# Attention: the copy of the values, half of the first norm and the turning of the states change place

### What is the reference?

```python
def _L0_gnn_ref(x, adj, Wg0, bg0, Wg1, bg1, Wih, Whh, bih, bhh):
    h = jax.nn.relu(jnp.einsum('ts,bsh->bth', adj, x @ Wg0 + bg0))
    h = jax.nn.relu(jnp.einsum('ts,bsh->bth', adj, h @ Wg1 + bg1))
    for p in range(1, MAX_SKIP + 1):
        nw = Tv // p
        wins = h[:, :nw * p, :].reshape(Bv * nw, p, Hd)
        last = _lstm_last(Wih[p - 1], Whh[p - 1], bih[p - 1], bhh[p - 1], wins)
        idx = jnp.arange(nw) * p + (p - 1)
        h = h.at[:, idx, :].set(last.reshape(Bv, nw, Hd))
    return h

def _L1_gnn_ref(h, W, adj):
    qkv = h @ W
    qkv = qkv.reshape(Bn, Nn, 3, H, HEAD_DIM).transpose(2, 0, 3, 1, 4)
    q, k, v = (qkv[0], qkv[1], qkv[2])
    mask = jnp.where(adj == 0, -jnp.inf, 0.0)
    scores = jnp.einsum('bhid,bhjd->bhij', q, k) / np.sqrt(HEAD_DIM) + mask
    attn = jax.nn.softmax(scores, axis=-1)
    out = jnp.einsum('bhij,bhjd->bhid', attn, v)
    return out.transpose(0, 2, 1, 3).reshape(Bn, Nn, OUT_DIM)

x = _layernorm(x + _L0_gnn_ref(x, adj, ...), axis=-1)
x = _layernorm(x + _L1_gnn_ref(x, L1_gnn_W, adj), axis=-1)
```

### Which lines change?

VectorE instead of ScalarE copies the values of every group but the first, between its maxima of heads 2 and 3. GpSimd no longer gathers the states; TensorE turns those of all groups where they lie, with a step of 64 elements between neighbours, and does so right behind the scores instead of behind the transposes of the third head's probabilities. From group 3 on GpSimd instead of VectorE norms batches 2 and 3 of x1, with a semaphore of its own (`x1_half`), for which the readers of x1 and the next writer of y wait as well. The product of the probabilities and the values of group g - 1 comes behind the transposes of head 1 of group g instead of ahead of them.

```diff
@@ gpsimd
-            def gather_state(g, q):
-
-                if not exists(g) or g < IN_PLACE:
-                    return
-                reach(pool, hgT_mm, g - 1)
-                pool.tensor_copy(hg[q][:], state[:, :, bass.ds(g * GB, GB)].rearrange("k t b -> k b t")).then_inc(hg_done, 1)
...
                 pool.wait_ge(scaled_done, g + 1)
                 pool.wait_ge(x1_done, g + 1)
+                reach(pool, x1_half, g - FIRST + 1)
                 pool.tensor_tensor(z_of(g)[:], z_of(g)[:], x1_of(g), ALU.add).then_inc(z_done, 1)
+
+            def half_norm1(g, q):
+                if not exists(g):
+                    return
+                pool.wait_ge(rstd1_done, g + 1)
+                for b in range(GB // 2, GB):
+                    last = pool.tensor_scalar(x1_of(g)[:, b, :], y[q][:, b, :], mv1[q][:, b, 0:1], rstd1[q][:, b:b + 1],
+                                              ALU.subtract, ALU.mult)
+                last.then_inc(x1_half, 1)
...
             lstm_schedule(pool, job, between)
-            pool.wait_ge(hid_done, ALL_JOBS)
...
                 rstd_1(g + 3, r)
+                half_norm1(g + 3, r)
                 rstd_2(g - 2, q)
-                gather_state(g + 5, r)
@@ tensor, turn_states and turn_x1
-                if g < IN_PLACE:
-
-                    pe.wait_ge(hid_done, HALF_JOBS)
-                else:
-                    pe.wait_ge(hg_done, g - IN_PLACE + 1)
+
+                pe.wait_ge(hid_done, HALF_JOBS if g < GROUPS // 2 else ALL_JOBS)
...
                 for b in range(GB):
-                    h = state[:, :, g * GB + b] if g < IN_PLACE else hg[q][:, b, :]
-                    mm = pe.transpose(bank[:, HGT_BANK.get(g, TOKEN_BANK), batch(b)], h, ident[:])
+                    mm = pe.transpose(bank[:, HGT_BANK.get(g, TOKEN_BANK), batch(b)], state[:, :, g * GB + b], ident[:])
...
                 pe.wait_ge(x1_done, g + 1)
+                reach(pe, x1_half, g - FIRST + 1)
@@ tensor, body
                 turn_probs(g, 0)
+                turn_probs(g, 1)
                 values(g - 1, r)
-                turn_probs(g, 1)
                 turn_x1(g + 2, q)
                 masks(g + 1)
                 scores(g + 1, r)
+                turn_states(g + 4, q)
                 turn_probs(g, 2)
-                turn_states(g + 4, q)
                 turn_probs(g, 3)
@@ scalar, body (copy_v is gone, first_v in its place for group 0)
                 exponentials(g, q, 1)
-                copy_v(g + 1, r)
                 exponentials(g, q, 2)
@@ vector
                 reach(dve, x1_done, g - 1)
+                reach(dve, x1_half, g - 1 - FIRST)
...
-                for b in range(GB):
+
+                for b in range(GB if g < FIRST else GB // 2):
                     last = dve.tensor_scalar(x1_of(g)[:, b, :], y[q][:, b, :], mv1[q][:, b, 0:1], rstd1[q][:, b:b + 1],
...
+            def copy_v(g):
+                if not exists(g):
+                    return
+                dve.wait_ge(v_mm, g + 1)
+                reach(dve, pv_mm, g - 2)
+                dve.tensor_copy(v[g % 3][:], bank[:, VALUE_BANK, :].rearrange("t (b d) -> t b d", b=GB)).then_inc(v_done, 1)
...
                 copy_k(g + 1, r)
                 maximum(g, 2)
+                copy_v(g + 1)
                 maximum(g, 3)
                 copy_q(g + 1, r)
```

More of the change, by code:

```diff
@@ L40 @@
 FIRST = 3
-IN_PLACE = 5
 MASKED = -1e30
@@ L166, in build @@
         early_mem.close()
-        hg = [sb(ctx, f"hg{q}", [P, GB, STEPS]) for q in range(2)]
         y = [sb(ctx, f"y{q}", [P, GB, DIM]) for q in range(2)]
@@ L283, in build @@
             sem(s) for s in ("cell_done", "tanh_done", "hid_done", "hid_hi_done", "hid_split", "last_hi_done", "last_split"))
-        hg_done, hgT_mm, y_done, bn1_done, mv1_done, rstd1_done, x1_done = (
-            sem(s) for s in ("hg_done", "hgT_mm", "y_done", "bn1_done", "mv1_done", "rstd1_done", "x1_done"))
+        hgT_mm, y_done, bn1_done, mv1_done, rstd1_done, x1_done, x1_half = (
+            sem(s) for s in ("hgT_mm", "y_done", "bn1_done", "mv1_done", "rstd1_done", "x1_done", "x1_half"))
         x1T_mm, x1T_done, q_mm, q_done, k_mm, k_done, v_mm, v_done = (
@@ L1064, in copy_x1T, with first_v @@
                 act.copy(x1T[q][:], bank[:, X1T_BANK.get(g, TOKEN_BANK), :]).then_inc(x1T_done, 1)
[L1066 to L1071, removed]
+            def first_v():
+                act.wait_ge(v_mm, 1)
+                act.copy(v[0][:], bank[:, VALUE_BANK, :].rearrange("t (b d) -> t b d", b=GB)).then_inc(v_done, 1)
             def copy_oT(g, q):
@@ L1154, in between @@
                     first_q()
-                    copy_v(0, 0)
+                    first_v()
                 if n == 4:
@@ L1464, in last_half @@
                 dve.wait_ge(rden_done, g + 1 + i)
+                if i == 0:
+                    dve.wait_ge(x1_half, g - FIRST + 1)
                 heads = slice(half.start * HEADS, half.stop * HEADS)
```

### What does the profiler show before the change?

One profiled execution on the slowest core, in us unless ns is written; L12 is line 12 of the kernel. 1 busy time (PEld: TensorE's weight loads), 2 busy tenths in 40 slices (PEclk: granted clock), 3 DMA queues, 4 the chain that ended last, 5 costly groups with the idle time before them and its releaser, 6 DMA issues.

```text
span 479.1 us, 9899 instructions
## 1 busy us (share of the span) xinstructions
PE 453.6 (95%) x3477; PEld 366.2 (76%) x3477; DVE 363.1 (76%) x780; ACT 369.3 (77%) x991; POOL 221.6 (46%) x245
## 2 busy tenths in 40 slices
PE   8999999999999999999999999987999999999972
PEld 7899898867777899999888877865666676667651
DVE  1787788887777777777665568676899999999765
ACT  3688888887676666676765656579999999999995
POOL 1033333446354533333432223211488888887655
PEclk9999999999999999999999999999999999999996
DMA  6332120100000000000000001000011131111003
GB/s 175 112 89 62 45 62 25 44 1 0 1 2 0 1 1 1 0 0 2 0 1 0 0 24 44 1 23 23 25 46 45 47 84 53 46 46 45 25 25 88
DMA packets 30508, 15.73 MB, mean 33 GB/s; under 512 B 1120, under 2 KB 30464, under 8 KB 30464
## 3 DMA queue, kind: packets, MB, share of 16 engines
q1 hardware_dynamic: 30112, 15.01, 11.1%
q10 hardware_dynamic: 352, 0.15, 0.1%
HBM read 10.96 MB, written 4.19 MB: 32 GB/s over the span
## 4 chain that ended last, share of the span: by engine, by line
PE 71%; ACT 18%; DVE 6%; issue 4%; POOL 1%; ACTq 0%; POOLq 0%; DVEq 0%
PE bank L616 17%; PE bank L617 16%; PE bank L618 16%; ACT probs L1105 13%; PE bank L832 3%; PE bank L650 3%; PE bank L627 3%; DVE neg_max L1321 3%; PE bank L637 3%; PE bank L846 2%; PE bank L784 2%; PE bank L762 1%; PE bank L821 1%; ACT gate L1049 1%; ACT gate L1004 1%
## 5 line engine op out<-in xcount | busy, mean ns | idle before, releaser
L1049 ACT ACTIVATE gate<-bank,gate_bias 128x512 f32<-128x512 f32 (+1 forms) x182 | 112.7, 665 | 22.3 <-PE bank L618 21.2
L1105 ACT ACTIVATE probs<-bank,neg_max 128x128 f32<-128x128 f32 x240 | 86.0, 416 | 6.8 <-DVE neg_max L1321 6.8
L508 POOL TENSOR_TENSOR cell<-gate,cell 128x512 f32<-128x512 f32 (+1 forms) x32 | 43.0, 1345 | 80.4 <-ACT gate L1049 80.2
L616 PE MATMUL bank<-state_hi,wih_lo 128*128 128x512 f32 (+1 forms) x182 | 71.6, 393 | 1.5 <-ACT gate L1004 0.9
L618 PE MATMUL bank<-state_hi,wih_hi 128*128 128x512 f32 (+1 forms) x182 | 70.9, 390 | 0.0
L617 PE MATMUL bank<-state_lo,wih_hi 128*128 128x512 f32 (+1 forms) x182 | 70.9, 390 | 0.0
L1055 ACT ACTIVATE cell_tanh<-cell 128x512 f32<-128x512 f32 (+1 forms) x50 | 30.7, 614 | 50.3 <-DVE cell L1302 45.7
L1105 ACT ACTIVATION_READ_ACCUMULATOR probs<-bank,neg_max 128x1 f32 x240 | 61.3, 255 | 0.0
L616 PE MATMUL bank<-hid_hi,whh_lo 128*128 128x512 f32 (+1 forms) x128 | 49.8, 389 | 0.0
L617 PE MATMUL bank<-hid_lo,whh_hi 128*128 128x512 f32 (+1 forms) x128 | 49.0, 383 | 0.0
L618 PE MATMUL bank<-hid_hi,whh_hi 128*128 128x512 f32 (+1 forms) x128 | 48.9, 382 | 0.0
(11 more groups left out here) (147 smaller groups left out, 1067.0 us busy)
## 6 DMA issues: line engine op xcount, KB each, us to landing
xr<-in_x SPq DMA_DIRECT2D x32, 256.0 KB, 2.9
out_dram<-res SPq DMA_DIRECT2D x15, 256.0 KB, 2.4
w_raw<-in_L_gnn_Wih SPq DMA_DIRECT2D x4, 256.0 KB, 3.5
w_raw<-in_L_gnn_Whh SPq DMA_DIRECT2D x3, 256.0 KB, 3.2
out_dram<-res_last SPq DMA_DIRECT2D x2, 128.0 KB, 2.3
wqkv<-in_L_gnn_W SPq DMA_DIRECT2D x1, 192.0 KB, 2.6
wg<-in_L_gnn_Wg ACTq DMA_DIRECT2D x2, 64.0 KB, 2.3
bg_rows<-in_L_gnn_bg SPq DMA_DIRECT2D x2, 64.0 KB, 4.6
```

The source lines that it names most:

```text
L508: pool.tensor_tensor(c, columns(gate[j.turn][GATE_F], j.p), c, ALU.mult).then_inc(kept_done, 1)
L616: pe.matmul(out_bank, lo, x_hi, start=first, stop=False)
L1049: act.activation(columns(gate[j.turn][k], p), columns(bank[:, j.banks + k, :], p), GATE_FUNCTION[k], bias=gate_bias[:, 4 * (p - 1) + k:4 * ...
L1105: e = act.activation(probs[h][:, b, :], bank[:, S_BANK[h], batch(b)], ACT.Exp, bias=neg_max[:, h, b:b + 1], accum_out=den[q][:, b * HEADS ...
```

### How fast was the old version?

| what | value |
|---|---|
| time, median of 3 runs | 481.31 us (481.0 to 481.57) |
| the profiled execution: its own time, its span | 480.98 us, 479.1 us |
| granted TensorE clock over the span | 0.992 |
| busy over the span: PE, DVE, ACT, POOL | 453.6, 363.1, 369.3, 221.6 us |
| busy in 390 to 400 us, in the attention stage: PE, DVE, ACT, POOL | 9.61, 9.17, 9.55, 8.46 us |

### What was expected?

The prediction took a loop through ScalarE, TensorE and VectorE's first maximum to bound the kernel; 12 full groups at 0.25 us (3.0 us) and three late ones at 0.45 us (1.3 us) gave about 4.2 us less: 477.1 us, range 474.5 to 480.9 us.

### Faster or slower?

The edit saved 1.6% of the run time.

The changed kernel takes 473.7 us (473.42 to 474.01, 4 runs) against 481.31 us: a ratio of 0.9842, 95% interval 0.9825 to 0.9859. The two profiled executions differ by 7.0 us (480.98 and 474.01 us), their spans by 6.9 us.

What follows compares the result with a forecast made beforehand.

Steps and rivals of the forecast that it cites:

- this loop rules: Attention stage: the 9.48 us group is set by ScalarE's exponentials and copies, TensorE's masks and scores, VectorE's first maximum.
- the copy costs it 0.47 us: ScalarE's line: the value copy lasts 0.63 us, but by the starts around it costs some 0.47 us a group.
- TensorE lets only 0.25 us of the 0.47 us through: Full attention groups: TensorE's loop keeps about 0.25 us of the gain, 3.0 us over 12 groups.
- turning them earlier: TensorE: turning states right behind the scores gives back about 0.3 us; VectorE's residual and the keys' product no longer wait.
- the 1.3 us forecast for three late groups: Three groups near the end, where TensorE is slack, gain 0.45 us each, 1.3 us together.
- The price of the strided weight loads: TensorE's state turns: loads of 255 ns in place against 141 ns gathered, four costing up to 0.45 us more a group.
- TensorE's room: Attention stage: TensorE has little more room than its 0.29 us wait for the last exponential.
- The prediction's strongest way to a slower time: VectorE's maxima and query copy 0.6 us later, x1 transposes and masks held 0.15 us more a group: 483.3 us; slower 0.13.
- a sum of busy time: VectorE: gets a copy of about 0.69 us, gives up half a 1.20 us norm, carries 0.1 us more, nearly full.
- GpSimd had room for the half norm: GpSimd: loses a 1.08 us gather, takes half of 3.24 us of norms; plus 0.55 us, within its room, off the loop.

### Why the direction was right and the size too small

**The main cause.** A loop sets the length of a group of four batches: ScalarE's line from the first to the last exponential, then the masks and scores of TensorE and VectorE's first maximum, back to the first exponential of the next group. The copy of the values stood in the first part, and the change takes it out. The timelines show both parts (start, us, engine, line, operation, [idle before]; PEld is TensorE's weight load, here that of the masks). Before:

```profile
385.73 0.37 ACT L1105 ACTIVATE probs<-bank,neg_max 128x128 f32<-128x128 f32 x1 [0.45 <-DVE neg_max L1321]
...
392.51 0.31 ACT L1105 ACTIVATION_READ_ACCUMULATOR probs<-bank,neg_max 128x1 f32 x1
...
392.87 0.14 PEld L821 LDWEIGHTS bank<-mask,ident_bf 32*32 32x32 bf16 x16 [0.53 <-ACT probs L1105]
...
395.21 0.37 ACT L1105 ACTIVATE probs<-bank,neg_max 128x128 f32<-128x128 f32 x1 [0.45 <-DVE neg_max L1321]
```

After:

```profile
391.52 0.37 ACT L1098 ACTIVATE probs<-bank,neg_max 128x128 f32<-128x128 f32 x1 [0.17 <-DVE neg_max L1313]
...
397.83 0.30 ACT L1098 ACTIVATION_READ_ACCUMULATOR probs<-bank,neg_max 128x1 f32 x1
...
398.18 0.14 PEld L817 LDWEIGHTS bank<-mask,ident_bf 32*32 32x32 bf16 x16 [0.28 <-ACT probs L1098]
...
400.52 0.37 ACT L1098 ACTIVATE probs<-bank,neg_max 128x128 f32<-128x128 f32 x1 [0.26 <-DVE neg_max L1313]
```

The stretch of the exponentials, with the copies between them, took 7.09 us (385.73 to the end at 392.82) and takes 6.61 us (391.52 to 398.13); the way back takes 2.39 us in both. So a group went from 9.48 to 9.01 us, shorter by just what the copy had cost the line, 0.47 us. With that copy alone put back on ScalarE the changed kernel took 481.81 us, ratio 1.0003 to the kernel before, at 9.49 us a group, 7.10 and 2.39 us. That this loop rules and that the copy costs it 0.47 us was forecast, and it held.

**The step that failed: that TensorE lets only 0.25 us of the 0.47 us through.** The prediction counted up to 0.45 us more a group for turning the states where they lie, took 0.3 us off for turning them earlier, and left 0.25 us of gain for 12 groups, 3.0 us. (With the 1.3 us forecast for three late groups that is 4.3 us; the prediction wrote 4.2.) In fact all of the 0.47 us came through: 0.46 us in each of 12 groups, 5.6 us. Two things were mis-sized.

- The price of the strided weight loads. The prediction multiplied the difference of the durations, 255 less 141 ns, by four. From the first matmul of the turn to the first of the following transposes a strided turn takes 0.69 us and a dense one 0.49 us: 0.20 us, less than half. And with dense turns in place of the strided ones (other data) the whole kernel took 473.83 us, ratio 0.9841, no less than with the strided ones: the masks' weight load only waited longer for the last exponential, 0.41 us a group instead of 0.23 us.
- TensorE's room. The prediction saw one wait of 0.29 us and called the engine nearly full. Told by starts instead of busy time, a group of TensorE is made up thus (us; from the timelines of both kernels, at the group that begins near 384 and 390 us):

| from the start of ... to the start of ... | before | after |
|---|---|---|
| scores, to the outputs' turn (in it the states and heads 2 and 3) | 2.47 | 2.66 |
| outputs' turn, to the keys | 0.61 | 0.44 |
| keys, to the values and queries | 1.19 | 1.04 |
| values and queries, to head 0 | 1.83 | 1.83 |
| head 0, to the turn of x1 | 2.07 | 1.98 |
| turn of x1, to the masks | 0.94 | 0.69 |
| masks, to the scores | 0.37 | 0.37 |
| sum | 9.48 | 9.01 |

The block with the strided turns grew by 0.19 us. The keys and the values, which had waited behind VectorE's residual and scaling, gave back 0.17 and 0.15 us, close to the 0.3 us forecast. So here TensorE came out 0.13 us ahead, where the prediction had it pay 0.15 us. The two stretches from head 0 to the masks gave 0.34 us together, most of it the wait for the last exponential ahead of the masks; how the 0.34 us split changes from group to group. The table says where TensorE's starts moved closer, not why: its sum is the loop's length. These are the rows of the timeline of before on which the table stands:

```profile
383.76 1.17 PE L832 MATMUL bank<-keys,queries 32*128 32x128 f32 x32
...
386.23 0.60 PE L890 MATMUL bank<-ident,oT 128*128 128x128 f32 x4
...
386.84 1.10 PE L784 MATMUL bank<-x1T,wqkv 128*128 128x512 f32 x2
...
388.03 1.13 PE L803 MATMUL bank<-wqkv,x1T 128*128 128x128 f32 x8
...
389.86 0.60 PE L846 MATMUL bank<-ident,probs 128*128 128x128 f32 x4
...
391.93 0.66 PE L772 MATMUL bank<-ident,x_rest 128*128 128x128 f32 x4
...
393.24 1.17 PE L832 MATMUL bank<-keys,queries 32*128 32x128 f32 x32
```

and those of after:

```profile
389.54 1.17 PE L828 MATMUL bank<-keys,queries 32*128 32x128 f32 x32
...
392.20 0.60 PE L886 MATMUL bank<-ident,oT 128*128 128x128 f32 x4
...
392.64 1.02 PE L780 MATMUL bank<-x1T,wqkv 128*128 128x512 f32 x2
...
393.68 1.13 PE L799 MATMUL bank<-wqkv,x1T 128*128 128x128 f32 x8
...
395.51 1.04 PE L842 MATMUL bank<-ident,probs 128*128 128x128 f32 x8
...
397.49 0.66 PE L768 MATMUL bank<-ident,x_rest 128*128 128x128 f32 x4
...
398.55 1.17 PE L828 MATMUL bank<-keys,queries 32*128 32x128 f32 x32
```

The matmul durations overlap their neighbours, so TensorE could read 9.61 us busy out of 10 and still be waiting for others. The Trainium skill, in "Perfetto Trace Analysis", section "Identifying the Most-Contended Engine", says that matmul busy time is no good measure of how close a kernel is to roofline, the engine's peak. The trace agrees: at 9.61 us busy TensorE's period still shrank by 0.47 us.

**What was right about VectorE, and why the rest of the change counts.** The prediction's strongest way to a slower time was VectorE: the third and last maximum and the query copy come later behind the copy of the values and hold back the turn of x1. That is a real chain, and the half norm on GpSimd shortens it. In each of the following runs the stretch of the exponentials takes 6.61 us, and what differs is the way back, 2.39 us in the changed kernel. With the copy moved and nothing else changed the kernel took 478.51 us, at 9.41 us a group, 2.79 us of it the way back: ScalarE waited 0.46 us for the turned x1, and TensorE for VectorE's norm. With the rest of the change in, but the whole norm on VectorE, it took 477.69 us at 9.33 us a group (way back 2.71 us), and TensorE waited 0.36 us for the norm. So the half norm that VectorE gives to GpSimd (1.20 us of norm before, 0.65 to 0.86 us after) does more than balance a sum of busy time; it lies on the very chain that the moved copy makes the longest, and is worth 3.4 to 4.0 us. The early turn of the states adds 1.5 to 1.8 us: with it put back behind head 2 the kernel took 475.46 us, the way back 2.56 us, and the residual waited 0.45 us a group again. The parts do not add up to the whole one by one, because each only makes room for what ScalarE gave up. That GpSimd had room for the half norm held: it is 9.45 us busy out of 10 and no engine of the main chain waits for it.

**The late groups.** There 0.45 us each was forecast for three groups and 0.47 us measured over two.

**What stays open.** Whether the new place of the values matters is not settled: with the states and the values both at their old places in TensorE's order the kernel took 475.76 us (ratio 0.9854 to 0.9887), with the states alone at theirs 475.46 us (0.9857 to 0.989). Gathering the states on GpSimd beside its half norm was not tried. How much further ScalarE's line could shrink before TensorE or VectorE sets the group was not tried either; the loop leads by little, since in 4 of the 11 groups from 344 to 434 us the masks already start 0.02 to 0.04 us later behind the last exponential than in the others.

### What carries over to other kernels?

When one engine's line lies in the loop that sets the period, price an operation to be taken out of it by the spacing between the starts around it (0.47 us here, for a copy of 0.63 us). This kernel gave that price back in full only because the engine that took the copy over was given room on the chain behind it: with the copy moved alone 3.1 us came through, with half the norm moved on and the states turned earlier 7.6 us. Cost the moved operation by what starts later behind it, and look for what else can leave that stretch. Judge TensorE's room by the starts of its matmuls in one period; price a slower weight load by the distance between starts, and look whether a wait stands behind it that takes it up, as the wait for the last exponential did here. Where a matmul's row shows no wait, look at the row of its weight load too (0.28 us here).

### What did the runs show of the hardware?

A 128x128 float32 weight load with 256 bytes between neighbouring elements took 254 ns at the median against 141 ns for a dense one, but four such turns moved TensorE's next start by only 0.20 us more than four dense ones. The Trainium skill, "SBUF — State Buffer", section "Specifications (TRN2)", says that each access which crosses to a new 16-byte line pays a penalty. The load times agree with it in direction.
